# RWKV attention in units of four sequences by half the channels, image tokens first

**Profiler page.** The page is one execution under the profiler, slowest core; times in us unless marked ns, Lnnn a source line. Parts: engine busy times, 40 slices in busy tenths (PEclk is TensorE's granted clock), DMA queues, the critical chain, the costliest instruction groups (busy, mean ns, idle before and its releaser), DMA issues.

```text
span 562.3 us, 8232 instructions
## 1 busy us (share of the span) xinstructions
PE 484.6 (86%) x2572; PEld 323.6 (58%) x2572; DVE 458.0 (81%) x595; ACT 364.4 (65%) x517; POOL 154.9 (28%) x214
## 2 busy tenths in 40 slices
PE   1964887888888889977999989999989899699997
PEld 1854666776677667763444444344434343588886
DVE  1461899999999999955999979999979999655553
ACT  1353477887888788543555569999868987534330
POOL 1412297788778867620000000000000000000000
PEclk9987899999999999997999999999999899799999
DMA  8750000010000001010000000000000000144433
GB/s 276 260 174 1 2 19 19 20 38 19 19 19 37 19 20 38 20 57 2 0 0 0 0 0 1 1 0 0 1 0 1 0 0 3 36 133 128 136 126 112
DMA packets 18948, 24.38 MB, mean 43 GB/s; under 512 B 2153, under 2 KB 13421, under 8 KB 18929
## 3 DMA queue, kind: packets, MB, share of 16 engines
q1 hardware_dynamic: 18112, 24.14, 13.1%
q10 hardware_dynamic: 816, 0.00, 0.1%
HBM read 14.70 MB, written 9.44 MB: 43 GB/s over the span
## 4 chain that ended last, share of the span: by engine, by line
PE 40%; DVE 36%; issue 15%; ACT 7%; POOL 1%; DVEq 1%; ACTq 0%; POOLq 0%
PE PSUM L655 20%; PE PSUM L728 13%; DVE BIG L1153 10%; DVE gmax L1308 5%; DVE BIG L1318 5%; DVE WORK L1149 4%; DVE st L1118 3%; PE PSUM L505 2%; DVE WORK L1134 2%; PE PSUM L541 1%; ACT WORK L1030 1%; ACT WORK L1034 1%; PE PSUM L598 1%; DVE WORK L1325 1%; DVE mv L1122 1%
## 5 line engine op out<-in xcount | busy, mean ns | idle before, releaser
L655 PE MATMUL PSUM<-XQ,WT 128*128 (+1 forms) x936 | 206.7, 383 | 12.1 <-ACT WORK L1034 4.6
L655 PEld LDWEIGHTS PSUM<-XQ,WT 128*128 128x128 f16 x936 | 91.9, 99 | 126.4 <-issue 13.6
L541 PE MATMUL PSUM<-BIG 128*128 128x288 f32 x384 | 102.3, 413 | 7.6 <-DVE WT L1114 7.6
L541 PEld LDWEIGHTS PSUM<-BIG 128*128 128x128 f32 x384 | 72.2, 194 | 25.0 <-DVE WT L1114 7.8
L728 PE MATMUL PSUM<-WT,XQ 128*128 128x256 f16 x648 | 71.5, 274 | 0.0
L728 PEld LDWEIGHTS PSUM<-WT,XQ 128*128 128x128 f16 x648 | 63.6, 98 | 7.8 <-issue 0.2
L475 POOL PARTITION_ALL_REDUCE tot<-amax x4 | 1.5, 373 | 226.3 <-DVE amax L1234 226.3
L1153 DVE RECIPROCAL BIG<-BIG 128x579 f32<-128x579 f32 x16 | 59.9, 3745 | 1.6 <-POOL BIG L409 1.6
L558 PE MATMUL PSUM<-BIG,WORK 128*128 128x256 f32 x128 | 34.5, 392 | 22.8 <-DVE WORK L1156 22.8
L944 ACT COPY BIG<-PSUM 128x512 f32 (+1 forms) x54 | 31.5, 584 | 34.5 <-PE PSUM L655 34.5
L1059 ACT ACTIVATE WORK<-BIG,sc 128x1536 int16 (+1 forms) x17 | 26.7, 1573 | 33.6 <-DVE XQ L1419 33.6
(11 more groups left out here) (131 smaller groups left out, 791.8 us busy)
## 6 DMA issues: line engine op xcount, KB each, us to landing
h_scratch<-WORK SPq DMA_DIRECT2D x18, 256.0 KB, 2.0
XQ<-h_scratch SPq DMA_DIRECT2D x18, 256.0 KB, 2.7
XQ<-in_txt SPq DMA_DIRECT2D x16, 256.0 KB, 2.8
out<-WORK SPq DMA_DIRECT2D x16, 256.0 KB, 2.2
WORK<-in_x SPq DMA_DIRECT2D x3, 512.0 KB, 7.4
BIG<-in_L_tok_W SPq DMA_DIRECT2D x1, 768.0 KB, 5.0
BIG<-in_L_ffn_w_gate SPq DMA_DIRECT2D x1, 768.0 KB, 9.7
WT<-in_L_ffn_w_up SPq DMA_DIRECT2D x1, 768.0 KB, 11.3
```

What stands on the lines that cost most here:

```text
L541: last = nc.tensor.matmul(PSUM[:, bank + oh, 0:SEQS * T], projT[n][:, ih, oh * P:(oh + 1) * P], xm[p][:, ih * SEQS * T:(ih + 1) * SEQS * T ...
L655: last = nc.tensor.matmul(PSUM[:, m, :], wT[a][:, ih, m * P:(m + 1) * P], xq[:, bass.ds(j, 1), 2 * b:2 * b + 2, ih, :].rearrange("p j r t ...
```

**Old kernel.**

| what | us |
|---|---|
| median of 3 runs | 565.38 (565.08 to 565.45) |
| the profiled execution, its time / its span | 564.79 / 562.3 |
| busy: PE, DVE, ACT, POOL | 484.6, 458.0, 364.4, 154.9 |
| reciprocal of the attention (L1153), 16 x 3.745 | 59.9 |
| projections (L541, PE), 384 x 413 ns, overlapped in part | 102.3 |

**Reference program.**

```python
h = concat([patches(x) @ W.T + b + pos, txt], axis=1)      # 32 x (16 + 128) x 256
# attention, on n = layernorm(h)
xm = n * time_mix + shift(n) * (1 - time_mix)              # shift: one token back, 0 in front
k, v, r = xm @ Wk.T, xm @ Wv.T, xm @ Wr.T
k = exp(minimum(k, 60)); kv = k * v
decay, first = exp(-exp(time_decay)), exp(time_first)
# S_t = decay * S_(t-1) + y_t, for y = kv and for y = k
wkv = first * kv + S_prev(kv); wk = 1e-16 + first * k + S_prev(k)
h = h + (sigmoid(r) * wkv / wk) @ Wo.T
h = h + ffn(layernorm(h))       # gate, up, down; 16-bit quantisation with scales over the whole tensor
```

**Change tried.** The attention goes through 18 units. A unit is one half of the channels (128 partitions) with 512 tokens. Units 0 and 1 hold the image tokens of all 32 sequences, as 32 segments of 1 + 16 columns; their last scan states and last shifted tokens go into `seeds`. Each later unit holds four sequences as four segments of 1 + 128 columns, and its zero columns are filled from `seeds`, so that the text scans go on where the image scans ended. The decay row is 0 in each segment's first column. The clamp and the multiplication by the reciprocal move from VectorE to GpSimd. All loops over the attention are unrolled. Image segments take 32 x 17 = 544 columns (SEGW), text segments 4 x 129 = 516 (TXTW). The host hands in patches, token weight, projections, identity and text in the layout in which the kernel keeps them. The quantisation of the second feed-forward weight moves from ahead of the attention to behind it.

```diff
-        decay_row = cut("BIG", W)
+        decay_img = [cut("BIG", SEGW) for _ in range(CH)]
+        decay_txt = [cut("BIG", TXTW) for _ in range(CH)]
+        seeds = cut("BIG", 3 * CH * B).rearrange("p (k h b) -> p k h b", k=3, h=CH)
...
 GpSimd
-            def step(i, p, s4=True, a2=True, a3=True):
-                if s4:
-                    keep_img(i - 1, 1 - p)
-                denominator(i, p)
-                numerator(i, p)
-                norm(i + 3, 1 - p, s1=a3, s4=s4)
-                if a2:
-                    mix(i + 2, p)
-                if a3:
-                    img_columns(i + 3, 1 - p)
+            def clamp(v):
+                pool.wait_ge(S["exp_k"], v + 1)
+                nc.gpsimd.tensor_scalar(tokens(ke[v % 2], v), tokens(ke[v % 2], v), EXP_CLAMP, 0.0, ALU.min, ALU.max
+                                        ).then_inc(S["ke_min"], 1)
+            def quotient(v):
+                r = rw[v // CH % 2][v % CH]
+                pool.wait_ge(S["num"], v + 1)
+                pool.wait_ge(S["rec"], v + 1)
+                nc.gpsimd.tensor_tensor(r, r, z[v % 2], ALU.mult).then_inc(S["rw"], 1)
...
+            norm1(0, *LN1_LOADS[0])
+            pool.wait_ge(S["img_mv"], 1)
+            norm_rows(2, 0, PX, ("img_ve", "img_rs", "img_nm"), 0)
+            norm1(1, *LN1_LOADS[1])
+            weight_total(0)
+            for v in range(-3, NV):
+                if v >= 1:
+                    quotient(v - 1)
+                if v >= 0:
+                    denominator(v)
+                    numerator(v)
+                if 0 <= v + 1 < NV:
+                    clamp(v + 1)
+                if 0 <= v and v % 2 == 1 and LN1_AHEAD + v < NCH:
+                    norm1(2 + v // 2, LN1_AHEAD + v - 1, LN1_AHEAD + v + 1)
+                if v >= 3:
+                    norm2(v - 3)
+                if v + 3 < NV:
+                    mix(v + 3)
+            quotient(NV - 1)
+            weight_total(1)
+            for c in range(NV - 3, NALL):
+                norm2(c)
...
 TensorE
-            warm_up(WARM[0])
-            prep(0, NTOKW + 1)
-            for f in range(KT):
-                if f < KT - 1:
-                    prep(NTOKW + f + 1, NTOKW + f + 2)
-                tok(f)
-            tok_pos()
-            prep(NTOKJ, NATTJ)
+            warm_up(WARM[0], zeros)
+            tok_pos()
+            for f in range(KT):
+                if f % 2 == 0:
+                    pe.wait_ge(S[f"tok_in{f // 2}"], 16)
+                tok(f)
...
 VectorE
+            def s3d(v):
+                k = ke[v % 2]
+                if not image(v):
+                    nc.vector.tensor_copy(segments(k, v)[:, :, 0], seeds[:, 0, v % CH, of_group(v)]).then_inc(S["ke_seed"], 1)
+                    dve.wait_ge(S["ke_seed"], v - 1)
+                dve.wait_ge(S["ke_min"], v + 1)
...
+                row, width = (decay_img, SEGW) if image(v) else (decay_txt, TXTW)
+                nc.vector.tensor_tensor_scan(Pd[v % 2][:, 0:width], row[v % CH], k[:, 0:width], 0.0, ALU.mult, ALU.add
+                                             ).then_inc(S["pd"], 1)
...
+            for v in range(NV):
+                s3d(v)
+                s3n(v)
+                if v == 1:
+                    weight_low(0, NLATE)
+                if LN1_AHEAD + v < NCH:
+                    s1(LN1_AHEAD + v)
+                if v >= 5:
+                    s4b(v - 5)
+                if v >= 3:
+                    s4a(v - 3)
+                s3r(v)
+                if v == NV - 3:
+                    weight_steps(1)
+            s4a(NV - 3)
+            s4b(NV - 5)
+            weight_units(1)
+            weight_values(1)
+            s4b(NV - 4)
+            weight_steps(2)
+            s4a(NV - 2)
+            s4b(NV - 3)
+            s4a(NV - 1)
+            s4b(NV - 2)
+            s4b(NV - 1)
```

More of the change, by code:

```diff
@@ L45 @@
 KEPT = 2
-WARM = (8, 8, 7, 7, 20)
+TOKX = C + PX * P
+GSEQ = 2 * SEQS
+NV = CH * (1 + B // GSEQ)
+SEGW = B * (NIMG + 1)
+TXTW = GSEQ * (NTXT + 1)
+LN1_LOADS = ((0, 2), (2, 6), (6, NCH))
+LN1_AHEAD = 6
+WARM = (8, 7, 7, 20)
 EXP_CLAMP = 1.1420073898156842e26
@@ L121, in fused_block @@
-        Pn = [Pn2[:, k * W:(k + 1) * W] for k in range(2)]
-        wint = Pn2[:, 0:HID].bitcast(I16)
-        Pd = [cut("WORK", W) for _ in range(2)]
-        assert used["BIG"] <= M * TOK and used["WORK"] <= 10240, used
[L127 to L131, removed]
+        proj_all = cut("BIG", 4 * CH * C)
+        projT = [proj_all[:, k * CH * C:(k + 1) * CH * C].rearrange("p (h o) -> p h o", h=CH) for k in range(4)]
@@ new lines, in fused_block @@
+        tok_all = cut("BIG", KT * TOKX)
+        tok_in = tok_all.rearrange("p (f n) -> p f n", f=KT)
+        pos_sel = cut("BIG", PX * C + P)
+        pos_bias = pos_sel[:, 0:PX * C].rearrange("p (x o) -> p x o", x=PX)
+        sel = pos_sel[0:PX + 1, PX * C:PX * C + P]
+        zeros = cut("BIG", P)
+        raw_ffn = [cut("BIG", CH * HID), WT[:, 2 * HID:4 * HID], WT[:, 4 * HID:6 * HID]]
+        seeds = cut("BIG", 3 * CH * B).rearrange("p (k h b) -> p k h b", k=3, h=CH)
+        z = [cut("BIG", CT * 2) for _ in range(2)]
@@ new lines, in fused_block @@
+        u = [cut("BIG", CT * 2) for _ in range(2)]
+        am = [cut("BIG", SEGW) for _ in range(2)]
+        xm_all = [cut("BIG", CH * GSEQ * P) for _ in range(2)]
+        xm = [[x[:, h * GSEQ * P:(h + 1) * GSEQ * P] for h in range(CH)] for x in xm_all]
+        rw_all = [cut("BIG", CH * GSEQ * P) for _ in range(2)]
+        rw = [[x[:, h * GSEQ * P:(h + 1) * GSEQ * P] for h in range(CH)] for x in rw_all]
+        x2 = [cut("BIG", 2 * C) for _ in range(2)]
+        xn = [cut("WORK", 2 * C) for _ in range(4)]
@@ new lines, in fused_block, with image, segments @@
+        h2 = [cut("WORK", 2 * C) for _ in range(4)]
+        ke = [cut("WORK", SEGW) for _ in range(2)]
+        kv = [cut("WORK", SEGW) for _ in range(2)]
+        Pd = [cut("WORK", SEGW) for _ in range(2)]
+        Pn = [cut("WORK", SEGW) for _ in range(2)]
+        wint = cut("WORK", HID).bitcast(I16)
+        assert used["BIG"] <= M * TOK and used["WORK"] <= 10240, used
+        def image(v):
+            return v < CH
+        def segments(buf, v):
+            n, length = (B, NIMG) if image(v) else (GSEQ, NTXT)
+            return buf[:, 0:n * (length + 1)].rearrange("p (s t) -> p s t", t=length + 1)
@@ L134, in fused_block, with tokens, shifted, plain @@
+        def tokens(buf, v):
+            return segments(buf, v)[:, :, 1:]
+        def shifted(buf, v):
+            return segments(buf, v)[:, :, 0:NIMG if image(v) else NTXT]
+        def plain(buf, v):
+            return buf.rearrange("p (s t) -> p s t", t=NIMG if image(v) else NTXT)
+        def of_group(v):
+            return slice(GSEQ * (v // CH - 1), GSEQ * (v // CH))
+        def place(c):
+            return c - ICH if c >= ICH else NCH + c
         xint = [xn[p].bitcast(I16) for p in range(2)]
@@ L157, in fused_block @@
         omt = sb("omt", [P, CH])
[L158 to L161, removed]
+        mhalf = sb("mhalf", [P, SEQS * NCH])
+        lneps = sb("lneps", [P, SEQS * NCH])
         warm = sb("warm", [P, 1])
[L163 to L168, removed]
+        NORMS = (SEQS, SEQS, PX, SEQS * NCH)
+        st = [sb(f"st{k}", [P, n, 6]) for k, n in enumerate(NORMS)]
+        mv = [sb(f"mv{k}", [P, n, 2]) for k, n in enumerate(NORMS)]
+        rs = [sb(f"rs{k}", [P, n]) for k, n in enumerate(NORMS)]
+        nm = [sb(f"nm{k}", [P, n]) for k, n in enumerate(NORMS)]
+        mn = [sb(f"mn{k}", [P, n]) for k, n in enumerate(NORMS)]
+        ve = [sb(f"ve{k}", [P, n]) for k, n in enumerate(NORMS)]
         xmax = sb("xmax", [P, NALL])
@@ L294, in _ @@
[L294 to L306, removed]
@@ L308, in _ @@
-            load_txt(0)
[L309 to L324, removed]
+            for k in range(KT // 2):
+                sp.dma_start(tok_all[:, 2 * k * TOKX:2 * (k + 1) * TOKX],
+                             tokx[:, 2 * k * TOKX:2 * (k + 1) * TOKX]).then_inc(S[f"tok_in{k}"], 16)
+            def load_txt(k):
+                a, b = LN1_LOADS[k]
+                sp.dma_start(XQ[:, a * 2 * C:b * 2 * C], txt[:, a * 2 * C:b * 2 * C]).then_inc(S[f"txt_in{k}"], 16)
@@ new lines, in _ @@
+            load_txt(0)
+            sp.dma_start(raw_ffn[0], wg).then_inc(S["ffn_in0"], 16)
+            sp.dma_start(proj_all, proj).then_inc(S["attn_in"], 16)
+            load_txt(1)
+            load_txt(2)
+            sp.dma_start(raw_ffn[1], wu).then_inc(S["ffn_in1"], 16)
+            sp.dma_start(raw_ffn[2], wd).then_inc(S["ffn_in2"], 16)
+            for c in range(NALL):
+                sp.wait_ge(S["h2_ready"], c + 1)
+                sp.dma_start(h2_dram[place(c)], h2[c % 4]).then_inc(S[f"h2_out{c % 4}"], 16)
@@ L327, in _ @@
+            for k in range(4):
+                sp.wait_ge(S[f"h2_out{k}"], 16 * len(range(k, NALL, 4)))
             sp.wait_ge(S["d_psum"], M * (NF - 1))
@@ new lines, in norm2, with mix @@
```

(278 more changed lines are left out.)

579 lines of the change are left out of this document (138 added, 441 removed).

**Predicted.** The prediction took GpSimd to replace VectorE as the attention's limit. Prologue -14, attention -6 and tail +8 us sum to -12, giving 553 us, put at 552 us as some tail work may hide; range 540 to 563.

**After the run.** Run time went up by 3.3%.

The changed kernel takes 583.91 us (median of 4 runs, 579.53 to 586.37) against 565.23 us (4 runs of the kernel before, 563.89 to 565.45): 1.0327 times as long, 95% interval 1.0263 to 1.0392. So it is slower, outside the forecast range on the side that was given a chance of 0.10. Its profiled execution was its fastest, 579.53 us with a span of 577.7 us.

The account below looks back on a forecast made before the run.

Parts of the forecast that it names:

- the side that was given a chance of 0.10: Whole kernel: the changed kernel comes out slower than the one before, chance 0.10, against faster 0.87 and same 0.03.
- -14 us in the prologue: Start to first reciprocal: tokens ready sooner, GpSimd reduction still ahead of the first mix; first reciprocal near 55 us, from 69.3.
- -6 us in the attention: First to last reciprocal: 18 narrower units with GpSimd as the limit take 158 us against 164.7 us.
- +8 us in the tail: Last reciprocal to gate product, 25.4 us before: second weight's reduction, standstill and integers and third weight's steps add about 8 us.
- 15 us off for inputs that need no transposes: Prologue: token transposes and copies go, so image tokens should be ready near 19 us instead of 33.7 us.
- 9.6 us ... so GpSimd becomes the limit: Attention: GpSimd takes over last multiplication and clamp, needs 9.6 us per unit, stretched by VectorE as before, and sets the pace.
- 9.0 us to the last eight: Attention: GpSimd needs only 9.0 us in each of the last eight units, which have no first norm.
- The forecast's 8.7 us: Attention: VectorE's estimated time per unit with narrower operations, without the last multiplication (1.17 us) and the clamp (0.49 us).
- The named way to the slow side: Attention: GpSimd, stretched by VectorE, needs 11.2 us per unit, adding 27 us; slower was given 0.10.
- The 578 us named there: Whole kernel: the time near which it ends if GpSimd needs 11.2 us per attention unit.

**Why the prediction was wrong.**

The forecast was 552 us, the sum of -14 us in the prologue, -6 us in the attention and +8 us in the tail. Measured in the traces: -12.7, +21.1 and +7.6 us.

- **Prologue, right.** The forecast took 15 us off for inputs that need no transposes. Laid-out inputs let the tokens end at 19.2 us instead of 33.7, and the first reciprocal starts 12.7 us sooner. The reduction ahead of the first mix does cost GpSimd a standstill on either side, 5.7 and 7.6 us.
- **Tail, right in size and cause.** The second weight's reduction there brings 5.5 us of standstill before it and 6.8 us behind it. With that weight's work put back ahead of the attention the tail shrank from 33.0 to 25.5 us and the kernel's time went from 583.9 to 573.8 us.
- **Attention, the step that failed.** The forecast took as the length of a unit what GpSimd has to do in it, "9.6 us ... so GpSimd becomes the limit". It gave 9.6 us to each of nine units and 9.0 us to the last eight, 158 us in all. That work was sized well: GpSimd was busy 140.6 of 161 us, in which 15 units passed, 9.4 us each. But a unit takes 10.93 us between reciprocals, and the last eight take 10.8 us each: GpSimd has to stand still in between, for it is one link in a ring of waits: TensorE for GpSimd, ScalarE for TensorE, GpSimd for ScalarE. That the busy time of the fullest engine is the time of a unit holds only if the order of work on the others never makes it wait.
- **The main cause of the measured time.** The diff also changed ScalarE's order, and the forecast never read it. Before, first * kv of a step (L808) stood ahead of exp(k) of the next (L818). After, it stands behind. So in every second unit GpSimd's numerator of unit v waits for exp(k) of unit v + 1, that for TensorE's projection, that for GpSimd's mix. Putting first * kv and the second half of the gate back ahead of exp(k), with nothing changed on the other engines, took the kernel from 583.9 to 567.9 us: 16.0 of the 18.7 us by which the change had made it slower. In the traces a unit went from 10.93 to 10.26 us, 11.4 us in 17 units; every second gap between reciprocals in the middle of the attention went from 12.6 to 13.0 us down to 10.8 us. How the 16 us split into the wait itself, the low granted clock of TensorE behind its pauses, and operations of GpSimd drawn out by VectorE was not measured apart.
- **GpSimd's load, real but second.** The quotient moved back to VectorE alone gave 586.2 us, no gain: the ring closes through the mix without it, and VectorE then waits for the numerator too, 9.3 us in all. With ScalarE's order mended as well it gave 562.9 us, another 4.9 us. That is what the quotient on GpSimd costs, and it shows only once the ring is broken. The clamp moved back alone gave 576.4 us, 7.5 us less. It stands on GpSimd between numerator and mix, so this may be its load or a shorter ring; no run has it with ScalarE's order mended.
- **What the order does not explain.** It made the kernel slower than before, but it is not the whole miss of the forecast. The attention took 185.8 us in the trace against 158 us forecast; with the order mended it took 174.4 us, and with the quotient on VectorE too 169.6 us. About 11 us are left. In that last trace two of the 17 gaps between reciprocals are 12.0 and 11.9 us: the first, in which VectorE also makes the low parts of the weights, and the one in which it does the first steps of the second weight. The forecast counted both as ordinary units. The other fifteen average 9.7 us. Why these take longer than 9.0 to 9.6 us stays open.
- **The units themselves** bring nothing to VectorE. With ScalarE's order mended and the quotient on VectorE it sets the pace again, busy 153.7 of 161 us, and 17 x 9.98 = 169.7 us stand against 164.7 us before, though the clamp is off it. VectorE was busy 9.5 us of such a unit. The forecast's 8.7 us makes 9.4 us with the 0.72 us that the quotient took there, so that term was sized well; the other 0.45 us of the 9.98 VectorE stood idle.
- **The named way to the slow side** had the symptom, 11.2 us for a unit, with the wrong ground, GpSimd's work drawn out by VectorE to that length: it was busy 9.4 us of a unit. Operations of GpSimd are drawn out (below), but in the kernel before they were too: its denominator took 2.26 us on average, an addition of the same width beside it 1.21 us. The 578 us named there don't follow from its own terms: 17 x 11.2 us are 26 us more than before, which with -14 and +8 us gives 585 us.

The Trainium skill, Perfetto Trace Analysis, Identifying the Most-Contended Engine, says to optimise the engine with the highest occupancy first. By that rule work comes off GpSimd, busy 87% of the attention. Of the two runs that do it alone, the one with the quotient measured +2.3 us and the one with the clamp -7.5 us, while a new order on ScalarE, busy 60%, measured -16.0 us; so here the measurement decides against the rule as the first step. The same page says, under Optimization Strategy, to follow that engine's gaps to what they wait for, and, under Tensor Engine Instruction, that ScalarE, VectorE and GpSimd work strictly first in, first out. With both the trace agrees: with the quotient moved, GpSimd stood idle for 3.3 us ahead of the numerator, and the operation that released it had stood in ScalarE's order behind one that it did not need.

**What to carry to other kernels.**

When work is handed between engines or loops are rolled out anew, compare each engine's order of instructions before and after, not only its busy time: an operation put behind one that belongs to the next tile takes on that one's waits. If no engine is over 90% busy and three wait for each other in turn, look for the ring and break it at the operation that needs nothing of what it waits for; before that, moving work can gain nothing, as the quotient showed here with +2.3 us. A gain that fails alone can be real behind another limit, so test it again once that is gone.

**What the runs showed of the hardware.**

**GpSimd and VectorE hold each other up, both ways.** In the changed kernel, 128 to 133 us, both engines (start, us, engine, line and operation):

```profile
129.28 1.18 POOL L369 TENSOR_TENSOR BIG<-BIG 128x512 f32<-128x512 f32 x1
129.60 1.95 DVE L1045 TENSOR_TENSOR_SCAN WORK<-BIG,WORK 128x516 f32<-128x516 f32 x1
130.41 2.20 POOL L396 TENSOR_TENSOR BIG<-BIG 128x512 f32<-128x512 f32 x1
```

The scan, 1.23 us at its shortest, took 1.95 us when it began during the mix; the quotient, 1.27 us at its shortest, took 2.20 us when it began during the scan. The Trainium skill, SBUF — State Buffer, Who interferes with whom, says that a VectorE instruction with two SBUF inputs contends with a GpSimd instruction that reads SBUF and that the later one blocks. The trace agrees, for the scan too, with 0.7 to 0.9 us a time.

**A partition reduction between ordinary operations is dear on GpSimd.** The reduction itself takes 0.38 us. Ahead of it stand 5.7 us of idle time for which the profile shows no wait, behind it 6.85 us until the next ordinary operation:

```profile
252.88 0.38 POOL L400 PARTITION_ALL_REDUCE wtot<-wloc  x1 [5.71 <-issue]
260.11 0.18 POOL L341 TENSOR_TENSOR ve<-mv,lneps 128x2 f32<-128x2 f32 x1 [6.85 <-issue]
...
271.75 0.38 POOL L400 PARTITION_ALL_REDUCE wtot<-wloc  x1 [5.71 <-issue]
272.04 0.42 POOL L429 PARTITION_ALL_REDUCE tot<-amax  x1
```

Two reductions in a row pay once. In the prologue a small copy ran straight behind the reduction, and the standstill, 7.6 us, came behind the copy. The Trainium skill, GPSIMD Engine Reference, Instruction dispatch, gives about 6 us for the first call of freshly loaded code. Idle times of about that size stand in this trace at every switch, 5.7 us each time ahead of a reduction and 6.85 and 7.6 us on the way back; that they are the loading of code is not shown.

**A short pause of TensorE costs twice.** In the changed kernel the granted clock was 1.00 from 137.5 to 141.4 us; then TensorE did 0.15 us of work in 3.9 us, and the granted clock of the next 4 us was 0.60 (columns as in the tables of stretches: length, PE, PEld, DVE, ACT and POOL busy with their counts, granted clock, DMA share, GB/s):

```profile
141.40:145.30 3.90, 0.15 (x2) 0.00 (x0) 1.91 (x8) 3.90 (x8) 3.66 (x8) 0.97 0.01 2
145.30:149.30 4.00, 3.96 (x11) 3.23 (x12) 2.84 (x1) 0.68 (x2) 3.84 (x4) 0.60 0.01 2
149.30:152.00 2.70, 2.70 (x11) 1.55 (x11) 2.29 (x5) 0.67 (x2) 2.37 (x7) 1.00 0.26 97
```

In the kernel before, the granted clock was 1.00 over the same part of the attention.
